# Loading and storing whole images in one transfer each, in a two-layer convolution kernel

**Trace summary.** One profiled execution on the slowest core, in us unless ns is written; L12 is line 12 of the kernel. 1 busy time (PEld: TensorE's weight loads), 2 busy tenths in 40 slices (PEclk: granted clock), 3 DMA queues, 4 the chain that ended last, 5 costly groups with the idle time before them and its releaser, 6 DMA issues.

```text
span 242.3 us, 2019 instructions; the slowest of 8 cores (240.0 to 242.3 us)
## 1 busy us (share of the span) xinstructions
PE 195.3 (81%) x530; PEld 97.9 (40%) x530; DVE 170.9 (71%) x483; ACT 121.3 (50%) x187; POOL 35.6 (15%) x45
## 2 busy tenths in 40 slices
PE   0512993488799999999999993799967999999940
PEld 0512441333444554454455441344423544555510
DVE  4477299859998999899799961959739988723000
ACT  2020155033575776575675660556607765686640
POOL 2930060060033014000320000500023000000000
PEclk9985599689999999999999999689999999999996
DMA  6999999999999999999999999999999999999994
GB/s 100 302 331 333 328 334 342 310 344 304 321 331 331 308 340 367 330 327 289 302 339 308 322 333 290 336 320 319 289 311 314 346 408 344 347 350 352 348 360 178
DMA packets 13611, 77.45 MB, mean 320 GB/s; under 512 B 1696, under 2 KB 1824, under 8 KB 13600
## 3 DMA queue, kind: packets, MB, share of 16 engines
q1 hardware_dynamic: 9504, 51.63, 63.4%
q0 software_dynamic: 4096, 25.69, 34.1%
HBM read 51.63 MB, written 25.69 MB: 319 GB/s over the span
## 4 chain that ended last, share of the span: by engine, by line
PE 44%; DMA 32%; DVE 16%; SPq 2%; ACT 1%; issue 1%; DVEq 0%
PE slot L534 42%; DMA out<-images 19%; DMA images<-in_x 12%; DVE images L459 6%; DVE bn L376 5%; PE mean_ps L578 1%; DVE shifted L451 1%; PE stats_ps L565 1%; ACT images L292 1%; DVE shifted L447 1%; SPq L219 1%; PE stats_ps L571 1%; SPq L226 1%; ACT square_out L282 0%; DVE moments L380 0%
## 5 line engine op out<-in xcount | busy, mean ns | idle before, releaser
L534 PE MATMUL slot<-shifted,w_scaled 128*128 128x448 f32 x224 | 97.1, 567 | 9.4 <-DVE images L459 6.5
L534 PE MATMUL slot<-images,w_scaled 128*128 128x448 f32 x224 | 94.5, 562 | 0.0
L459 DVE SCALAR_TENSOR_TENSOR images<-slot,bias,images 128x896 f32<-128x896 f32 x56 | 64.0, 1143 | 21.6 <-PE slot L534 21.4
L292 ACT ACTIVATE images<-slot,bias 128x896 f32<-128x896 f32 x56 | 56.2, 1006 | 36.3 <-PE slot L534 30.2
L376 DVE BATCH_NORM_STATS2 bn<-images 128x6 f32<-128x448 f32 x112 | 62.3, 612 | 15.0 <-DMA images<-in_x 15.0
L282 ACT ACTIVATE square_out<-images,shift_guess 128x896 f32<-128x896 f32 x56 | 57.9, 1034 | 27.2 <-DVE images L459 27.2
L534 PEld LDWEIGHTS slot<-shifted,w_scaled 128*128 128x128 f32 x224 | 41.7, 196 | 47.2 <-issue 33.5
L534 PEld LDWEIGHTS slot<-images,w_scaled 128*128 128x128 f32 x224 | 43.6, 198 | 39.9 <-issue 39.7
L269 POOL DMA_INDIRECT shifted<-in_x,index x32 | 30.5, 955 | 144.6 <-issue 73.1
L297 ACT ACTIVATE small<-small 128x1 f32<-128x1 f32 x16 | 3.2, 203 | 37.3 <-DVE small L409 19.9
L578 PE MATMUL mean_ps<-x_stats_g,w_scaled 128*128 128x1 f32 x32 | 6.0, 256 | 8.1 <-DVE w_scaled L424 5.1
(11 more groups left out here) (42 smaller groups left out, 58.3 us busy)
## 6 DMA issues: line engine op xcount, KB each, us to landing
images<-in_x SPq DMA_DIRECT2D x24, 896.0 KB, 12.8
out<-images SPq DMA_DIRECT2D x24, 896.0 KB, 14.7
images<-in_x SPq DMA_DIRECT2D x8, 448.0 KB, 15.4
out<-images SPq DMA_DIRECT2D x8, 448.0 KB, 15.8
shifted<-in_x,index POOLq DMA_INDIRECT x32, 13.2
params<-in_parameters SPq DMA_DIRECT2D x1, 239.0 KB, 3.4
offs<-in_offsets SPq DMA_DIRECT2D x1, 1.0 KB, 1.8
```

Source lines behind the costliest of these rows:

```text
L292: nc.scalar.activation(group(image(n), g), products_in(slot_of(1, t)), ACT.Identity, bias=bias1[:, n % 2, :]).then_inc(l1_evacuated, 1)
L459: V.scalar_tensor_tensor(group(image(n), g), products_in(slot_of(0, t)), bias0[:, n % 2, :], group(image(n), g), ALU.add, ALU.add, accum_o ...
L534: ins = nc.tensor.matmul(into[:, k, :], weight, from_[:, k, :], start=True, stop=True)
```

**Starting point.**

- time, median of 3 runs: 250.06 us (249.82 to 250.35)
- span of the profiled execution: 242.3 us (slowest core; the eight are 240.0 to 242.3)
- TensorE matmul busy: 195.3 us (81%)
- VectorE busy: 170.9 us (71%)
- ScalarE busy: 121.3 us (50%)
- DMA: 77.45 MB, mean 320 GB/s over the span
- loads: 24 of 896 KB, median 12.8 us from issue to landing; 8 of 448 KB, 15.4 us
- stores: 24 of 896 KB, median 14.7 us; 8 of 448 KB, 15.8 us
- gathers: 32, median 13.2 us

**Reference program.**

```python
def reference(x, L0_conv_weight, L0_conv_bias, L0_conv_offsets, L1_conv_weights):
    # x: (64, 64, 112, 112) f32
    x = x + _L0_conv_ref(_gn(x), L0_conv_weight, L0_conv_bias, L0_conv_offsets)
    x = x + _L1_conv_ref(_gn(x), L1_conv_weights)
    return x
```

**Modification.** Of image 0 the load, and of image 7 the store, keep their four chunks. Every other load and store is one transfer of the whole image with one semaphore. A load into a used buffer waits for the whole store of the image before it there, the first statistics of an image wait for its whole load, and the gather's wait on `x_loaded[..][0]` is not edited but now stands for the whole load, image 0 aside. A whole store waits for the last eviction of its image.

```diff
--- before.py
+++ after.py
@@ -212,14 +212,22 @@
         @block.sync
         def _(sp):
             def load(n):
-                for j in range(CHUNKS):
-                    if n >= IMAGE_BUFS:
-
-                        sp.wait_ge(stored[n % IMAGE_BUFS][j], 16 * image_uses(n - IMAGE_BUFS))
-                    sp.dma_start(image(n)[:, chunk_span(j)], x_images[n, :, chunk_span(j)]) \
-                        .then_inc(x_loaded[n % IMAGE_BUFS][j], 16)
+                if n == 0:
+                    for j in range(CHUNKS):
+                        sp.dma_start(image(0)[:, chunk_span(j)], x_images[0, :, chunk_span(j)]) \
+                            .then_inc(x_loaded[0][j], 16)
+                    return
+                if n >= IMAGE_BUFS:
+
+                    sp.wait_ge(stored[n % IMAGE_BUFS][0], 16 * image_uses(n - IMAGE_BUFS))
+                sp.dma_start(image(n)[:], x_images[n]).then_inc(x_loaded[n % IMAGE_BUFS][0], 16)
 
             def store(n):
+                if n < IMAGES - 1:
+
+                    sp.wait_ge(l1_evacuated, (n + 1) * GROUPS)
+                    sp.dma_start(out_images[n], image(n)[:]).then_inc(stored[n % IMAGE_BUFS][0], 16)
+                    return
                 for j, (first, end) in enumerate(CHUNK_GROUPS):
 
                     sp.wait_ge(l1_evacuated, n * GROUPS + end)
@@ -244,9 +252,9 @@
                 store(n)
 
             for b in range(IMAGE_BUFS):
-                for j in range(CHUNKS):
-
-                    sp.wait_ge(stored[b][j], 16 * len(range(b, IMAGES, IMAGE_BUFS)))
+                sp.wait_ge(stored[b][0], 16 * len(range(b, IMAGES, IMAGE_BUFS)))
+            for j in range(1, CHUNKS):
+                sp.wait_ge(stored[(IMAGES - 1) % IMAGE_BUFS][j], 16)
 
         @block.gpsimd
         def _(pool):
@@ -371,8 +379,10 @@
 
             def x_stats(n, k):
                 first = k * PIECE // GROUP
-                if k * PIECE == chunk_span(chunk_of(first)).start:
-                    dve.wait_ge(x_loaded[n % IMAGE_BUFS][chunk_of(first)], 16 * image_uses(n))
+                if n == 0 and k * PIECE == chunk_span(chunk_of(first)).start:
+                    dve.wait_ge(x_loaded[0][chunk_of(first)], 16)
+                elif k == 0:
+                    dve.wait_ge(x_loaded[n % IMAGE_BUFS][0], 16 * image_uses(n))
                 return V.bn_stats(bn[:, k, :], image(n)[:, k * PIECE:(k + 1) * PIECE])
 
             def x_moments():
```

**Forecast.** The prediction took the kernel to be bound by its transfers where the change acts, with a compute tail after. Its terms summed as 250 + 5 + 1 + 1 - 1 = 256 us, range 248 to 264.

**After the run.** New time over old: 1.0949, so slower.

| | before | after |
|---|---|---|
| time, median (range) | 249.99 us (249.82 to 250.35) | 273.78 us (272.44 to 275.91) |
| ratio to before | 1 | 1.0949, 95% interval 1.0895 to 1.1003 |
| spans of the eight cores | 240.0 to 242.3 us | 263.9 to 270.5 us |

The change makes the kernel slower by 9.5%, some 24 us. Some executions of a kernel fall into a slower state, with a lower granted clock on one half of the chip, and these are left out of all times and ratios here. The profiled core's span grew by 28.2 us; it is the slowest of eight in each profile, and the mean over the cores grew by 25.4 us (241.4 to 266.8).

A forecast was written before the change was run, and what follows sets the result against it.

The forecast's parts named there:

- may leave the engines idle for a moment, about 1 us more: Images 1 to 4: the gather waits for the whole load, which may briefly idle the engines; about 1 us lost.
- The hand-over from store to load, and the wait of the statistics: Image 7: load waits for the whole store, VectorE for the whole load; 2 to 8 us later, 5 taken.
- 1 us at image 6: Image 6: the same waits as at image 7, mostly swallowed by later waits; perhaps 1 us is not.
- load 7 would be issued at 170 us: Whole store of image 2 lands at 170 us, not near 175.9, as load 7 no longer competes.
- the 181 to 187 forecast: Load 7 complete at 181 to 187 us, where before a first piece was there at 179.17.
- The compute tail: After image 7's load: compute to the last eviction, 54 us, follows unshortened.
- The larger packets: Loads and stores: larger packets may give back a little, 1 us.
- the strongest way to a faster kernel: Queue 1: rows of 25 KB move 8% faster than 7 KB, saving 12 us, ending about 245; chance of faster 0.14.

**Why the prediction failed.**

The forecast was 256 us, slower by 6; measured were 273.8, slower by 24. The direction was right, the size was not.

**The main cause.** In the changed kernel the gather of an image waits for the whole load of that image, and the next load waits for the first chunk of that gather. So at the end of each load nothing is in flight: in the trace the DMA engines moved 0 GB/s from 35 to 38 us, and at images 1, 2 and 3 such holes took 5.7, 5.5 and 5.9 us of transfer (by the bytes missing against the kernel before). By 100 us the changed kernel had moved 25.0 MB where the kernel before had moved 31.5, and the gap of 6.5 MB, 20.4 us at 319 GB/s, was the same at 180 us. The kernel had no DMA time to spare (its two queues held 97.5% of the engines' time), so a hole early is lost for good: image by image the gathers of images 1 to 4 were issued 6.3, 13.3, 19.2 and 24.9 us later than before. With nothing changed but that the gather waits for all four chunks of its load, the kernel took 273.4 us, as slow as the whole change, with 24.9 MB moved by 100 us. When loads were then allowed to run ahead of the held gather, it took 256.2 us, with the three holes closed and 31.5 MB moved. And the changed kernel, with the gather released by a first part of the load, took 260.2 us, with 31.0 MB moved; the 4.1% that are left are about what the wait of the statistics and the whole stores cost each by itself (2.4 and 1.5%).

**The step that failed.** The prediction said that at images 1 to 4 the gather's wait for the whole load "may leave the engines idle for a moment, about 1 us more". That term was mis-sized: about 1 us was put for all of images 1 to 4, where three holes of 5.5 to 5.9 us make 17 us. In fact each hole holds three things in a row: from the last byte to the gather's issue, from there to its first bytes (34.5 to 38.5 us in the trace), and then the time in which the gather is alone, until its first chunk lands and frees the next load at 43.8 us. And the prediction put one such moment for the four images together. At images 4 to 6 a store was in flight at such a moment, and the gather's delay grew little more: 24.9, 29.4, 28.0 and 27.8 us at images 4 to 7. (A hole came back behind the load of image 7, but the stretch from that image's first statistics to the last eviction took 54 us with it as without it.)

**The hand-over from store to load, and the wait of the statistics.** The prediction put 5 us on these two at image 7, its largest term, and 1 us at image 6. Both waits cost something. With only the statistics' wait changed, at all images, the kernel took 257.1 us, 6.5 us over the kernel before beside it; with only the stores whole it took 253.9, 3.2 us over. The forecast that load 7 would be issued at 170 us, as the whole store of image 2 lands earlier than its last piece did, missed too: with only the stores whole it was issued at 174.9, and before its last piece at 175.9. In the changed kernel it was issued at 190.5 us, and not the store released it last (landed at 189.3) but the first chunk of the gather of image 6. Load 7 was complete at 206.9 us and not at the 181 to 187 forecast, because everything ahead of it had slid. Less the 20.4 us that were lost by 100 us it would stand at 186.5; that is an estimate, not a run.

**The compute tail.** That it "follows unshortened", 54 us, held: 53.9 us before and 54.0 after, from the first statistics of image 7 to the last eviction.

**The larger packets.** One microsecond was put for them, and 12 us was the strongest way to a faster kernel. The queue of the loads and stores took 153.6 us of the engines' time before and 152.6 after, with rows of 25 KB for those of 7 KB. Kernels whose transfers were all in chunks took 153.4 to 160.1 us (159.2 with only the gather's wait changed), so a gain of a few per cent by the larger rows is not excluded, but no run shows the 12 us, 8% of that time. The Trainium skill, "DMA: Bandwidth & Descriptors", section "Bandwidth", has a rule to batch transfers to at least 1 MiB for 75% or more of the peak, with rates, measured on transfers that GpSimd issued, that rise further up to 16 MB. By that rule the change from 0.9 to 3.2 MB would have been a gain. The time of this kernel shows none: with several transfers in flight the engines were already full with pieces of 0.9 MB. Before, the stores at the end moved 351 GB/s with the engines' share at 1.02. The Trainium skill, "HBM Reference", section "Specifications (TRN2)", puts the share of one core at about 358 GB/s. That is near this figure, but it was no ceiling here for a short stretch: the changed kernel, with the gather released by a first part of the load, moved 392 GB/s from 200 to 212 us.

**What to carry to other kernels.**

Before transfers are merged, list every wait on their semaphores, those that the diff does not touch too, and ask of each what is in flight while it waits. Where a load releases a gather and the gather releases the next load, the first signal must come while the rest of the load is still moving; one early signal brought the changed kernel here from 273.8 to 260.2 us, more than half of the loss. Here each of three holes cost 5.5 to 5.9 us of a full queue's time, so multiply such a hole by the number of stages where it comes.

**What the runs showed of the hardware.**

- The size of the rows mattered by a few per cent at most: 7 in 8 of the load and store bytes moved in rows of 25 KB instead of 7 KB, and the engines' time for them changed from 153.6 to 152.6 us, where kernels with 7 KB rows alone took 153.4 to 160.1.
- From the last bytes of a load to the first bytes of a gather that waited for it took over 3 us: the load's bytes ended before 35 us, the wait for it at 36.14, GpSimd began the gather at 36.91, and the engines moved nothing until 38 us.
- The engines' share does not tell the whole loss. Behind the hole at 36 us in the changed kernel the gather was alone, as load 2 was issued only at 43.76 us. Its bytes first came at 315 GB/s, and thinned out towards that moment, with the share still near full (stretches of the changed kernel, the last two columns share and GB/s):

```profile
40.00:41.00 1.00, 1.00 (x2) 0.34 (x1) 1.00 (x3) 0.30 (x1) 0.69 (x2) 0.50 0.99 315
...
42.00:43.00 1.00, 0.00 (x0) 0.00 (x0) 0.99 (x1) 0.00 (x0) 0.00 (x0) 0.50 1.30 265
43.00:44.00 1.00, 0.00 (x0) 0.00 (x0) 1.00 (x4) 0.80 (x1) 0.00 (x0) 0.50 0.94 201
44.00:45.00 1.00, 0.41 (x2) 0.41 (x2) 0.86 (x3) 0.33 (x2) 0.00 (x0) 0.50 0.78 158
```
